# Two transformer layers on one core: the next pair's first attention steps placed within the last feed-forward blocks

**Profile.** How to read it: one execution, slowest core, us unless ns; L and a number is a source line. 1 busy time by engine, 2 the same in 40 slices (tenths; PEclk the granted TensorE clock), 3 DMA queues, 4 the chain that set the end, 5 groups by cost and what they waited for, 6 DMA issues and landing times.

```text
span 2907.8 us, 71372 instructions
## 1 busy us (share of the span) xinstructions
PE 2443.3 (84%) x22569; PEld 1832.6 (63%) x22569; DVE 2207.0 (76%) x5869; ACT 1649.0 (57%) x4985; POOL 1511.2 (52%) x1916
## 2 busy tenths in 40 slices
PE   3688888898888988989889888898888988888987
PEld 2367665676655856667566676566665676656766
DVE  7787777877778686877868768687787877778777
ACT  3674446735477354763647536585456744467454
POOL 2583347733477244862458524584346833478334
PEclk6899999999999999999999999999999999999999
DMA  6100100001000100001000010000100001000010
GB/s 237 62 5 9 49 5 13 5 20 38 14 4 5 30 27 17 1 9 30 24 17 5 5 30 24 17 5 5 42 12 17 5 9 48 6 13 5 18 40 9
DMA packets 60850, 68.14 MB, mean 23 GB/s; under 512 B 6505, under 2 KB 53226, under 8 KB 60043
## 3 DMA queue, kind: packets, MB, share of 16 engines
q1 hardware_dynamic: 60430, 63.07, 7.0%
HBM read 46.20 MB, written 16.85 MB: 22 GB/s over the span
## 4 chain that ended last, share of the span: by engine, by line
PE 39%; DVE 20%; issue 19%; POOL 11%; ACT 6%; DVEq 1%; POOLq 0%; ACTq 0%; DMA 0%; SPq 0%
PE banks L722 9%; PE banks L723 9%; PE banks L724 9%; POOL arena L1250 5%; PE banks L777 2%; DVE small L1462 2%; POOL farena L1304 2%; PE banks L967 2%; POOL arena L1266 2%; ACT arena L1130 2%; DVE arena L1373 1%; DVE arena L1348 1%; DVE xs L1338 1%; ACT arena L1113 1%; DVE hf L1337 1%
## 5 line engine op out<-in xcount | busy, mean ns | idle before, releaser
L1304 POOL TENSOR_TENSOR farena<-farena 128x256 f16<-128x256 f32 x352 | 239.9, 683 | 528.2 <-ACT farena L1197 528.2
L1295 POOL TENSOR_TENSOR arena<-arena 128x1024 f16<-128x1024 f32 x128 | 272.6, 2130 | 336.6 <-ACT arena L1146 336.6
L1250 POOL TENSOR_SCALAR arena<-arena,small 128x128 f32<-128x128 f32 (+1 forms) x512 | 393.7, 781 | 99.3 <-DVE small L1388 99.3
L723 PE MATMUL banks<-htl,whi 128*128 128x256 f16 x1536 | 427.5, 278 | 0.0
L722 PE MATMUL banks<-hth,whi 128*128 128x256 f16 x1536 | 426.9, 278 | 0.0
L724 PE MATMUL banks<-hth,wlo 128*128 128x256 f16 x1536 | 426.8, 278 | 0.0
L1188 ACT ACTIVATE farena<-banks 128x256 f32<-128x256 f32 x352 | 134.3, 381 | 323.3 <-PE banks L724 272.3
L1139 ACT ACTIVATE arena<-banks 128x1536 f32<-128x1536 f32 x128 | 185.5, 1449 | 216.9 <-PE banks L975 216.9
L1266 POOL TENSOR_TENSOR arena<-arena 128x384 f32<-128x384 f32 x258 | 259.0, 1004 | 54.5 <-DVE arena L1361 54.4
L1130 ACT ACTIVATE arena<-arena,small 128x128 f32<-128x128 f32 (+1 forms) x512 | 277.3, 555 | 0.0
L722 PE MATMUL banks<-whi,hth 128*128 128x512 f16 (+2 forms) x644 | 224.5, 355 | 30.0 <-PEq L582 29.4
(11 more groups left out here) (223 smaller groups left out, 8145.5 us busy)
## 6 DMA issues: line engine op xcount, KB each, us to landing
arena<-in_wall_dram SPq DMA_DIRECT2D x16, 730.0 KB, 6.1
gate<-gates_dram SPq DMA_DIRECT2D x32, 256.0 KB, 3.3
stacks<-vl SPq DMA_DIRECT2D x48, 128.0 KB, 2.4
qst<-stacks SPq DMA_DIRECT2D x128, 48.0 KB
kst<-stacks SPq DMA_DIRECT2D x128, 48.0 KB
xin<-in_x_dram SPq DMA_DIRECT2D x18, 256.0 KB, 2.7
stacks<-q1h SPq DMA_DIRECT2D x32, 128.0 KB, 2.4
out_dram<-xs SPq DMA_DIRECT2D x16, 256.0 KB, 2.9
```

The lines of the kernel that those rows point to most:

```text
L723: nc.tensor.matmul(dst, lhs[0], rhs[1], start=False, stop=False, skip_group_check=skip)
L1250: nc.gpsimd.tensor_scalar(a, a, ri0[:, y, 2 * t + k:2 * t + k + 1], None, ALU.mult).then_inc(p_norm.handle, 1)
L1295: nc.gpsimd.tensor_tensor(p1l[:, y, 0:1024], p1[:, y, 0:1024], p1h[:, y, 0:1024], ALU.subtract).then_inc(lo_pool.handle, 1)
L1304: nc.gpsimd.tensor_tensor(fl[:, z, :], fa[:, (n - 1) % 3, :], fh[:, z, :], ALU.subtract)\
```

**Timings so far.**

| | before |
|---|---|
| median of 3 runs | 2907.49 us (2905.22 to 2907.88) |
| the profiled execution's own time | 2909.59 us |
| its span | 2907.8 us |
| TensorE busy | 2443.3 us (84%) |
| VectorE busy | 2207.0 us (76%) |
| ScalarE busy | 1649.0 us (57%) |
| GpSimd busy | 1511.2 us (52%) |
| mean granted TensorE clock | 0.95 |

**Computes.**

```python
h = layernorm(x) * (1 + ca) + sa
x = x + ga * L0_attn(h)      # 16 query heads, 8 key heads of 128; RMS norm, RoPE, window of 128
h = layernorm(x) * (1 + cb) + sb
x = x + gb * L0_ffn(h)       # 8 experts of 176, top 2, and a shared expert of 352, SiLU
h = layernorm(x) * (1 + ca) + sa      # second layer's modulation
x = x + ga * L1_attn(h)      # 32 heads of 8, causal, ALiBi
h = layernorm(x) * (1 + cb) + sb
x = x + gb * L1_ffn(h)       # silu(h W1) * (h W3), Hadamard transform, W2
```

**Patch.**

`first` moves from behind block 16 of `ff1` to behind block 12; steps 1 and 2 of the next pair's `at0` (now `ramp`) follow blocks 14 and 16, and once ahead of the loop. To leave them their banks, late gate-and-up products use banks 6 and 5 in `ff1`, and bank 4 for the last of `ff0`; the last three combine-weight products of `ff0` use bank 2. The first value projection (`v1`) and first step of `at1` stand one block earlier, the latter behind one block of gate-and-up and weight results fewer; the second sequence's layer-norm statistics move behind step 1 of `at1`. A new semaphore, `o_free`, is raised by the first operation of a residual (the only one that reads the bank); matmuls wait for it instead of `o_read`, which the second operation raises.

```diff
-             18: [("lnc", 2, 0), ("lnd", 2, 0)], 20: [("q1", 0)], 21: [("k1", 0)], 24: [("v1", 0)],
-             29: [("at1", 0)], 30: [("resf", 0, 1), ("lna", 2, 1)]}
-AFTER_AT1 = {1: [("lnb", 2, 1)], 2: [("lnc", 2, 1), ("lnd", 2, 1)], 3: [("q1", 1)], 4: [("k1", 1)],
+             18: [("lnc", 2, 0), ("lnd", 2, 0)], 20: [("q1", 0)], 21: [("k1", 0)], 23: [("v1", 0)],
+             28: [("at1", 0)], 30: [("resf", 0, 1)]}
+AFTER_AT1 = {1: [("lna", 2, 1), ("lnb", 2, 1)], 2: [("lnc", 2, 1), ("lnd", 2, 1)], 3: [("q1", 1)], 4: [("k1", 1)], 6: [("v1", 1)],
...
+AHEAD = {12: [("first",)], 14: [("ramp", 1)], 16: [("ramp", 2)]}
...
-for _u in range(20):
+for _u in range(3, 20):
...
-    ORDER += [("ff1", _v)] + AFTER_FF1.get(_v, [])
-    if _v == 2 * J1:
-        ORDER += [("first",)]
+    ORDER += [("ff1", _v)] + AFTER_FF1.get(_v, []) + AHEAD.get(_v, [])
...
-        gu_bank = (0, 1, 5)
+        gu_bank = ((0, 1, 5) * 9 + (4,), (0, 1, 5, 0, 1, 5, 0, 1, 5, 0, 1, 5, 6, 5, 6, 5))
+        ce_bank = (3, 4) * 12 + (3,) + (2,) * 3
...
-                    if v >= 3:
-                        wait(gu_read, n - 3)
+                    before, free = gu_before(f, v), gu_bank[f][v]
+                    if before is not None:
+                        wait(gu_read, n_gu(f, before))
+                    elif free == 6:
+                        wait(o_free, n_o(3, 0))
...
                     if w == 0:
-                        wait(gu_read, 2 * J0)
-                        wait(ce_read, 2 * J0)
+                        wait(gu_read, 26)
+                        wait(ce_read, 25)
...
                     if w == 0:
-                        wait(o_read, n_o(1, 1))
+                        wait(o_free, n_o(1, 1))
...
+                    elif kind == "ramp":
+                        at0(U0 + item[1], U0)
...
+                for u in (1, 2):
+                    at0(u)
                 with pe.Fori(0, NPAIR) as i:
...
                         ins, add = residual(bank[o_bank[(stage_, s)]], s, 1, xs[:, s], xs[:, s])
-                        link(ins)
+                        ins.then_inc(o_free.handle, 1)
+                        wait(o_free, n_o(stage_, s))
                         add().then_inc(o_read.handle, 1)
```

More of the change, by code:

```diff
@@ L94 @@
 for _v in range(2, 2 * J1 + 3):
-    ORDER += [("ff1", _v)] + AFTER_FF1.get(_v, [])
-    if _v == 2 * J1:
-        ORDER += [("first",)]
+    ORDER += [("ff1", _v)] + AFTER_FF1.get(_v, []) + AHEAD.get(_v, [])
 MISC, MISC_HI = {}, {}
 _hi = 0
-for _item in ORDER:
+for _item in [("at0", 1), ("at0", 2)] + ORDER:
     _uses = []
@@ L543, in build @@
         o_mm = signal("o_mm", 6)
+        o_free = signal("o_free", 6)
         o_read = signal("o_read", 6)
@@ L670, in ff_dims, with t1_at, gu_before @@
             return (J1 if f else J0), ("w1" if f else "g"), ("w3" if f else "u"), ("w2" if f else "d")
-        gu_bank = (0, 1, 5)
+        def t1_at(table, e, t):
+            return table[("t1", e % U0, t)] + e // U0 * len(table)
+        gu_bank = ((0, 1, 5) * 9 + (4,), (0, 1, 5, 0, 1, 5, 0, 1, 5, 0, 1, 5, 6, 5, 6, 5))
+        ce_bank = (3, 4) * 12 + (3,) + (2,) * 3
+        def gu_before(f, v):
+            return max((k for k in range(v) if gu_bank[f][k] == gu_bank[f][v]), default=None)
         o_bank = {(1, 0): 6, (1, 1): 7, (3, 0): 6, (3, 1): 7}
@@ L745, in qk_turn @@
                 def qk_turn(e, t):
-                    misc_begin(("t1", e, t))
+                    wait(misc_free, t1_at(MISC, e, t) - 1)
                     wait(k_norm, 2 * e + t + 1)
@@ L757, in qkv @@
                         wait(h_lo, n_ln(0, s, e == U0))
-                    if e % U0 == 0 and t == 0:
-                        wait(gu_read, NGU if e else 0)
+                    if e % U0 == 0:
+                        last_gu = max(v for v in range(2 * J1) if gu_bank[1][v] == t)
+                        wait(gu_read, n_gu(1, last_gu) - (0 if e else NGU))
                     wait(rope_mul, 2 * (e - 1) + t + 1)
@@ L773, in p_turn @@
                     wait(pt_lo, 2 * e + b)
+                    if e == 0:
+                        wait(gu_read, 0)
                     for kt in range(b + 1):
@@ L781, in scores @@
                 def scores(e):
-                    wait(misc_free, MISC[("t1", e, 1)])
+                    wait(misc_free, t1_at(MISC, e, 1))
                     wait(s_max, 4 * e)
@@ L799, in project @@
                     if g == 0:
-                        wait(o_read, n_o(3, 1) - 6 if s == 0 else n_o(0, 0))
+                        wait(o_free, n_o(3, 1) - 6 if s == 0 else n_o(0, 0))
                     for k in range(2):
@@ L812, in encode @@
                     if e == 0:
-                        wait(o_read, n_o(3, 0) - 6)
+                        wait(o_free, n_o(3, 0) - 6)
+                        wait(gu_read, 0)
                     v = e % 4
@@ L822, in encode, with at0 @@
                     last.then_inc(enc_mm.handle, 1)
-                def at0(u):
-                    if 0 <= u - 3 < U0:
+                def at0(u, lo=0):
+                    if lo <= u - 3 < lo + U0:
                         p_turn(u - 3, 0)
-                    if 0 <= u - 2 < U0:
+                    if lo <= u - 2 < lo + U0:
                         scores(u - 2)
-                    if 0 <= u - 1 < U0:
+                    if lo <= u - 1 < lo + U0:
                         qk_turn(u - 1, 0)
-                    if 0 < u < U0:
+                    if lo < u < lo + U0:
                         qkv(u, 0)
-                    if 0 <= u - 1 < U0:
+                    if lo <= u - 1 < lo + U0:
                         qk_turn(u - 1, 1)
-                    if 0 <= u - 3 < U0:
+                    if lo <= u - 3 < lo + U0:
                         p_turn(u - 3, 1)
-                    if 0 < u < U0:
+                    if lo < u < lo + U0:
                         qkv(u, 1)
-                    if 0 <= u - 4 < U0:
+                    if lo <= u - 4 < lo + U0:
                         project(u - 4)
@@ L851, in gate_up @@
                         wait(h_lo, n_ln(3 if f else 1, s))
-                    if v >= 3:
-                        wait(gu_read, n - 3)
+                    before, free = gu_before(f, v), gu_bank[f][v]
[3 more added lines that the diff above has]
+                        wait(o_free, n_o(3, 0))
                     elif f:
-                        wait(*((a_exp, W1G) if v == 2 else (a_max, 2 * W1G)))
-                    else:
-                        wait(*((pt_lo, 2 * U0) if v == 2 else (rope_mul, 2 * U0)))
-                    bk = bank[gu_bank[v % 3]]
+                        wait(*((a_exp, W1G) if free == 5 else (a_max, 2 * W1G)))
+                    elif free == 4:
+                        wait(ce_read, 24)
+                    else:
+                        wait(*((pt_lo, 2 * U0) if free == 5 else (rope_mul, 2 * U0)))
+                    bk = bank[gu_bank[f][v]]
                     bias = not f and j >= JB
@@ L878, in weigh @@
                     else:
-                        wait(ce_read, v - 1)
-                    nc.tensor.matmul(bank[3 + v % 2][:, 0:T], rows_[:, j * P:(j + 1) * P], ctt[:, s, :],
+                        wait(ce_read, v if ce_bank[v] == 2 else v - 1)
+                    if ce_bank[v] == 2:
+                        wait(misc_free, MISC[("v1", 0)])
+                    nc.tensor.matmul(bank[ce_bank[v]][:, 0:T], rows_[:, j * P:(j + 1) * P], ctt[:, s, :],
                                      start=True, stop=True).then_inc(ce_mm.handle, 1)
@@ L894, in down @@
                         else:
-                            wait(*((pv_read, W1G // 2) if f else (o_read, n_o(0, 1))))
+                            wait(*((pv_read, W1G // 2) if f else (o_free, n_o(0, 1))))
                     z = (n - 1) % 4
@@ L960, in turned_scores @@
                     if w == 0:
-                        wait(o_read, n_o(1, 0))
+                        wait(o_free, n_o(1, 0))
+                        wait(gu_read, 2 * J0)
                     mask = tri[:, 1, :].unsqueeze(1)
@@ L1022, in stage @@
                         misc_begin(item)
+                        if item[1:] == (2, 1):
+                            wait(ce_read, 2 * J0)
                         wait(ln_norm, n_ln(item[1], item[2], item[1:] == (0, 0)))
@@ L1091, in wait, with copy_hi @@
                     act.wait_ge(z.handle, z.count(i, n))
-                def copy_hi(dst, src, key, scale):
-                    wait(misc_mm, MISC[key])
+                def copy_hi(dst, src, at, scale):
+                    wait(misc_mm, at)
                     nc.scalar.activation(dst, src, ACT.Copy, scale=scale).then_inc(misc_hi.handle, 1)
@@ L1098, in qk_hi @@
                     copy_hi(qkh[:, e % 2, :, t * P:(t + 1) * P], misc[:, 0:3 * P].rearrange("p (k n) -> p k n", k=3),
-                            ("t1", e, t), 1.0 / WS)
+                            t1_at(MISC, e, t), 1.0 / WS)
                 def p_hi(e, b):
@@ L1146, in p1_hi, with at0 @@
```

(72 more changed lines are left out.)

6 lines of the change are left out of this document (3 added, 3 removed).

**Forecast.** The prediction took the kernel to be bound by latency around the boundary between pairs: 7 x (17.7 - 3.5) - 8 x 9.8 = 21 us saved, plus 11 us at 32-head attention, together 32 us: 2875 us, range 2848 to 2900 us.

**Effect.** Run time went down by 1.4%.

| | before | after |
|---|---|---|
| median | 2907.68 us (2905.22 to 2909.77, 4 runs) | 2867.97 us (2866.22 to 2871.97, 4 runs) |
| ratio | | 0.9861 (95% interval 0.9849 to 0.9873) |
| the profiled execution's span | 2907.8 us | 2869.4 us |
| busy TensorE / VectorE / ScalarE / GpSimd | 2443.3 / 2207.0 / 1649.0 / 1511.2 us | 2429.5 / 2211.6 / 1657.3 / 1522.5 us |
| mean granted TensorE clock | 0.95 | 0.959 |

The changed kernel is 39.7 us faster; 2875 us was forecast. It executes more instructions (71,711 against 71,372), part of the surplus being the two steps that are computed for a ninth pair. So no work was saved: waits were, and the granted clock rose a little (TensorE is busy for less, 2429.5 against 2443.3 us, with more matmuls).

A forecast was written before the change was run, and what follows sets the result against it.

The forecast's parts named there:

- Only waits can be won: Steps 1 and 2 inside feed-forward blocks 14 and 16: TensorE is full there, so only their 7.9 us of waits go.
- The steps' matmuls: Matmuls of attention steps 1 and 2, moved into the feed-forward: 9.8 us still to be done in each of eight bodies.
- The restart of the loop: Boundary between pairs: VectorE lost 3.3 us there, no attention left on TensorE hides it; 3.5 us charged at seven boundaries.
- A ninth set of the steps: Steps 1 and 2 run ahead of the loop and in all eight bodies, the last feeding nobody: 8 x 9.8 us charged.
- 1.4 us per body at the start of 32-head attention: TensorE's 2.35 us wait for VectorE's residual goes, layer-norm statistics give part back: 1.4 us x 8 = 11 us net.
- The chance of slower (0.11): Two steps stall the feed-forward stream 4 us per pair, restart costs 5 us: 42 us, about 2918 us; chance 0.11.

**Why the prediction held in sum, and which of its terms did not.**

**The main cause.** The gain of 39.7 us (2907.68 to 2867.97) comes from attention steps 1 and 2 of the next pair, which before stood alone at the head of each loop body and now run among the last feed-forward blocks. From the last down matmul to the first transpose of probabilities 17.90 us had passed, 7.9 of them waits of TensorE; now 1.73 us pass, and the feed-forward's end became 8.91 us longer by the steps' matmuls. With this part of the change and the early freeing of banks, but the old start of 32-head attention, the kernel took 2878.29 us (ratio 0.9895, 0.9868 to 0.9921); with the other parts but not this one it took 2906.74, as before. At the boundary the loop's edge has a share in it: with the two steps still exposed and the edge moved behind step 2 the 17.90 us became 14.20 (the whole kernel 2887.44), as VectorE's restart no longer held up the exposed steps and the granted clock there was 0.99 instead of 0.89. But the new order pays for its edge too, in the first attention. What is left without the edge was measured by writing out two pairs per loop body in both orders: between pairs that have no edge between them the old order takes 347.7 us and the new one 341.6. Of these 6.1 us, 3.5 lie at the boundary itself; 1.4 lie in the first attention and 1.3 between it and the first residual of the second feed-forward. No run shows how these 2.7 us come from the overlap, and the 1.3 may hold part of the earlier start of 32-head attention.

**Only waits can be won, since TensorE is full in those blocks: right.** TensorE's busy time hardly moved (2443.3 to 2429.5 us, at a mean granted clock of 0.95 and 0.959), the waits in the two steps fell from 7.9 to 0.7 us, and these 0.7 us were waits of the steps' transposes for ScalarE, none of the feed-forward stream for one of its two banks.

**The steps' matmuls, charged with 9.8 us in each body: too much by 0.9 us.** They lengthen the feed-forward by 8.91 us. The 9.8 were read off a stretch in which the granted clock was 0.89 on average; among the blocks it was 1.00. The prediction had set this slowed part against new waits, which came to 0.7 us. Over eight bodies this is 7 us, as much as the forecast of 2875 us was too high; the errors of the next term (4 us too dear) and of the last (5 us too generous) nearly cancel. That they cancel is luck.

**The restart of the loop, charged with 3.5 us per boundary because nothing is left to hide it: the place was wrong, the size near.** No restart is seen on TensorE at the boundary: the 1.73 us there are a wait for GpSimd, and they are there without an edge as well. VectorE stops for 3.41 us behind its residual (3.1 to 3.5 at the seven edges), and TensorE pays in step 3, with a wait of 2.29 us that is not there without an edge; the first attention takes 140.84 instead of 139.64 us. With two pairs in each loop body, so that four of seven crossings were gone, the changed kernel took 2853.62 us, 14.35 less, or 3.6 us for each; from pair to pair the trace of that kernel gives 2.9 us for an edge (344.5 against 341.6), and what the other 0.7 are was not found. In the sum the charge of 3.5 stood for all that a boundary still costs; by the landmarks that is 1.73 + 1.20 = 2.9 us. That it equals the price of an edge is chance: 1.73 is waited without an edge as well, and 1.20 is a difference between two kernels that both carry a restart; with only the early freeing of banks undone the same stretch took 139.73 us with its restart in place. The Trainium skill says on its page "Runtime: NRT & Kernel Launch", in "Instruction fetch mechanics", that a taken branch to a place outside the fetched window forces a fetch before execution goes on. The traces agree as far as they go: VectorE idles 3.1 to 3.7 us with nothing to wait for at every edge of the old and the new order, and in the new order 1.08 us and for ScalarE where the edge is written out; in the 10 us there the queue that brings instructions moves 6 or 7 packets with an edge and at most 1 without. That the idle time is that fetch from end to end no run shows.

**A ninth set of the steps, computed for no pair: right.** The last body is longer by it, 8.9 us that no later pair gives back; per pair the change wins 6.8 us.

**1.4 us per body at the start of 32-head attention: too much.** TensorE's wait for the residual did fall from 2.35 to 0.59 us, but of the 2.1 us won up to the first turned maxima 0.7 were left at the first residual of the second feed-forward, 0.7 x 8 = 6 us instead of 11. With the 32-head start and the early freeing alone the kernel took 2906.74 us, ratio 0.9992 (0.9982 to 1.0002), no difference from before; with only the early freeing undone it took 2868.71 us, as good as 2867.97. With only the 32-head start undone it was 2878.29 us, which points to more, but its runs spread from 2870.27 to 2883.26 us and its trace shows only 0.8 us per body for it (180.69 against 179.90). How much it is on top of the steps ahead stays open between nothing and 10 us. Where the rest went is not settled either. One stretch that became longer is that from the last scores of 32-head attention to its second residual, among the first blocks of the second feed-forward (from 14.0 to 15.1 us, medians), and there the granted clock differs. The windows view (stretch, busy time of PE, PEld, DVE, ACT and POOL with counts, granted clock, DMA share, GB/s), here before and then after, both from the end of the last scores of one body:

```profile
1801.90:1805.90 4.00, 2.82 (x48) 2.14 (x44) 1.99 (x3) 2.60 (x3) 0.75 (x1) 0.75 0.00 0
1805.90:1811.90 6.00, 5.30 (x92) 4.48 (x93) 3.94 (x8) 1.39 (x4) 2.80 (x2) 0.72 0.01 3
```

```profile
1773.70:1777.70 4.00, 3.34 (x47) 2.38 (x43) 0.99 (x2) 2.08 (x3) 0.24 (x1) 0.62 0.00 0
1777.70:1783.70 6.00, 4.78 (x88) 4.04 (x89) 4.24 (x8) 1.91 (x4) 2.76 (x2) 0.72 0.02 4
```

In the first 4 us the changed kernel's matmuls stand at a granted clock of 0.62 instead of 0.75, means over stretches that change between the two levels of 1.2 and 2.4 GHz. That this is what gives the earlier start back was not tried.

**The chance of slower (0.11) named a stall of the feed-forward stream and a dearer restart: neither came about.** No wait for the two banks is seen, and a crossing cost 2.9 us by the trace or 3.6 by the times, not 5.

**What an experiment nearly made me believe.** With the order of before and only the loop's edge moved behind step 2 the kernel took 2887.44 us, half of the gain. It looks as if half of the change were the edge's place. But that kernel has its edge where the old order waits in any case: with no edge there TensorE waits 2.7 us for GpSimd and then VectorE 3.8 us for ScalarE, as long as a restart. It takes 347.2 us per pair, about what the old order takes with no edge (347.7). At the changed kernel's edge VectorE has only 1.1 us to wait otherwise, so the restart is paid again (344.5 against 341.6 us), and the net part of the edge in its gain is 6.8 - 6.1 = 0.7 us per pair, or 1.3 if the two prices of an edge are compared (4.2 and 2.9).

**What to carry to other kernels.**

Where a software pipeline refills at the head of a loop, its first steps can be largely waits (7.9 of 17.7 us here), and they can be run among the last dense blocks of the body before: charge their matmuls in full at the clock of the place where they go, count the extra set at the end, and win the waits. A loop's edge can cost most of what an engine idles there (2.9 us of 3.1 to 3.5 here), even if the engine that bounds the kernel shows no gap at the edge itself; write out two bodies to price it, and place it where the engine that restarts slowly would wait anyhow. An earlier start of a stage is worth only what is left at the next landmark behind that stage.

**What the runs showed of the hardware that was not expected.**

- The loop's edge: VectorE idled 3.1 to 3.7 us (before), 3.1 to 3.5 us (after) and 3.4 to 3.6 us (two pairs per body, changed order, where an edge is left) with nothing to wait for. From pair to pair an edge cost 2.9 us in the changed order and 4.2 in the old one, where the granted clock over the exposed stretch was 0.89 to 0.91 with an edge in it and 0.99 to 1.00 without. Removing four crossings won 14.35 and 17.5 us, 3.6 and 4.4 us for each.
- The same edge, moved to a place where VectorE waited 3.8 us for ScalarE without it, left the pair at 347.2 us, against 347.7 with no edge and 351.6 with the edge among the exposed steps.
- Writing out two pairs per body, at twice the static program, made no new stall that the times show: both kernels only became faster.
